# Last mixture-of-experts layer of a graph network: gated results added into a table in DRAM by accumulating transfers, instead of gathered in the last norm

## The chip, the cores and the metric

The kernel runs on one core of a Trainium2 chip. The metric is the device time of one execution in microseconds; lower is better.

## The reference, cut to what matters

Four pairs of layers (a graph layer, then a feed-forward layer) run over 3125 nodes of 256 features, each with a residual and a layer norm ahead of it. The change touches the last feed-forward layer, a mixture of 16 experts of which each node uses 2:

```python
def _L3_ffn_ref(x, gate_w, gate_b, w1, b1, w2, b2, gamma, beta):   # here x is layernorm(x)
    gate_logits = x @ gate_w + gate_b                              # 16 experts
    topk_vals, topk_idx = jax.lax.top_k(gate_logits, 2)
    topk_w = jax.nn.softmax(topk_vals, axis=-1)
    h = jax.nn.relu(jnp.einsum('bsh,ehf->bsef', x, w1) + b1)       # 256 -> 512
    expert_out = jnp.einsum('bsef,efh->bseh', h, w2) + b2          # 512 -> 256
    sel = jnp.take_along_axis(expert_out, topk_idx[:, :, :, None], axis=2)
    moe = jnp.sum(topk_w[..., None] * sel, axis=2)
    y = x + moe
    mu = jnp.mean(y, axis=-1, keepdims=True); var = jnp.var(y, axis=-1, keepdims=True)
    return (y - mu) / jnp.sqrt(var + EPS) * gamma + beta
...
    x = x + _L3_ffn_ref(_layernorm(x, axis=-1)[None], ...)[0]      # the output
```

## The kernel before, in words

All nodes live in SBUF as 125 partitions by 25 tiles of 256 floats: `x` the residual, `y` the normalised rows. The program is a chain of phases, each with its own semaphores, and a phase starts when all engines have left the one before. The last four are:

1. `L3f_norm` and `L3f_router` make `y`, the one-hot picks `one` and `two` and their gates `w_one` and `w_two`.
2. `L3f_send` (`send_to_experts`). VectorE works out a slot for each of the 6250 (node, pick) pairs in a table in DRAM sorted by expert, in which every expert begins at a multiple of 256 rows (`PAIR_TILE`); 16 experts make 40 tiles of 256 rows. GpSimd then issues 50 indirect DMAs (25 tiles of nodes, 2 picks), each of which scatters 125 rows of 1 KB from `y` to their slots (L1626). Slots that no pair takes keep the zeros that were written long before, in the phase `degrees`.
3. `L3f` (`run_experts`) loops over the 40 tiles with two buffers of everything (h = t mod 2). TensorE's step t is written out by hand: layer 0 of tile t (L1729), turning the rows of tile t+1 (L1713, transposes), then the output layer of tile t-1 (L1740). ScalarE copies the turned rows and applies the hidden bias and ReLU (L1775, L1783). VectorE adds the output bias out of PSUM (L1823, in `finish`). ScalarE's queue stores the result of each tile to `results_by_expert` (L1788). SP loads everything, in one order, each behind its wait: in `load_tile(t)` the first layer's weights and bias (L1683, L1686), the rows of tile t+1 (L1674), the last layer's weights and bias (L1695, L1697). The last layer's weights wait for `written`, which VectorE raises when the tile two earlier has its bias, so SP's queue follows VectorE around the loop.
4. `L3f_last` (`last_norm`). GpSimd gathers for each tile of nodes the two result rows of every node (L1853, 50 indirect DMAs into a ring of 4 buffers). VectorE first adds beta to all of `x` (L1887), then for each tile adds the two gathered rows, weighted by the gates, into `y` (L1863) and takes its statistics (L1226); after every four tiles (a "quad") come seven small operations (L1233 to L1239), a square root on ScalarE, and the normalisation, gamma and residual of the quad before (L1893 to L1899). SP stores each quad (L1921).

The same `send_to_experts` and `run_experts` serve the first mixture (`L0f`, 6 experts), which keeps its way of working: its results are gathered by the next norm.

Elsewhere in the program accumulating indirect DMAs build the adjacency tables (`Chain.run`, L735, 128 elements of 2 or 4 bytes each, with `compute_op=ALU.add`), in windows of four DMAs. In `degrees` SP blanks the tables in DRAM (L878) in pieces of up to 3125 words a lane, spread over the windows of that chain.

Of the kernel before, what the change touches and what calls it, by code (L numbers as in the profile page):

```python
# [16 lines left out]
P = 125  # L17
# [1527 lines left out]
def send_to_experts(nc, name, c, a, y, one, two, slots, expert_of, table, numbering=None):  # L1545
# [14 lines left out]
    with Phase(nc, name) as ph:  # L1560
        step, counted, ready, set_ = (ph.sem(x) for x in ("dve_step", "counted", "slots_ready", "constants_set"))
        totals = ph.sem("totals_ready")
        sent = c["pool_dma"]
# [8 lines left out]

        @block.vector
        def _(dve):
            st = Steps(dve, step)
            tt = dve.tensor_tensor
            st.then(tt(both, one, two, ALU.add))
# [21 lines left out]
            dve.wait_ge(set_, 4)  # L1599
# [3 lines left out]
            st.then(dve.tensor_scalar(expert_of, exp_f, float(e - 1), 1.0, ALU.min, ALU.mult))  # L1603
            if numbering is not None:
                numbering.count(dve)
# [10 lines left out]
        @block.gpsimd  # L1616
        def _(pool):
            pool.iota(index_i, pattern=[[1, tiles]], base=0, channel_multiplier=0).then_inc(set_, 1)  # L1618
            pool.memset(before, 0.0).then_inc(set_, 1)
            pool.wait_ge(set_, 2)  # L1620
            pool.affine_select(out=before, in_=before, compare_op=ALU.is_ge, fill=1.0, base=0,
                               pattern=[[-1, LANES]], channel_multiplier=1).then_inc(set_, 2)
            pool.wait_ge(ready, 1)
            for t in range(NT):
# [8 lines left out]
def run_experts(nc, name, c, a, table, expert_of, hidden, last, out_table, func, beside=None, numbering=None):  # L1633
# [12 lines left out]
    xs = [a.take(2, D) for _ in range(2)]  # L1646
# [4 lines left out]
    rows_out = out_table[0:tiles * PAIR_TILE, :].rearrange("(t s p) d -> t p s d", p=LANES, s=2)  # L1651
    with Phase(nc, name) as ph:
# [10 lines left out]
        stored = [ph.sem(f"results_stored{h}") for h in range(2)]  # L1663
        ps_t = ph.psum("t", [LANES, DK, PAIR_TILE])
# [7 lines left out]
        def _(sp):  # L1672
# [3 lines left out]
            def load_tile(t, h, more=True):  # L1676
# [12 lines left out]
                if more:  # L1689
                    sp.wait_ge(turned, t + 1)  # L1690
                    load_rows(t + 1, 1 - h)
# [77 lines left out]
        def _(act):  # L1769
# [37 lines left out]
            step(tiles - 1, 1, more=False)  # L1807
            store(tiles - 1, 1)
            for h in range(2):
                act.wait_ge(stored[h], 16 * turns + 16)  # L1810

        @block.vector
        def _(dve):
            dve.sem_inc(written, 2)
            for h in range(2):
                dve.sem_inc(stored[h], 16)

# [54 lines left out]
def last_norm(nc, name, a, combine, x, y, gamma, beta, out):  # L1872
# [3 lines left out]
    g, b = a.take(D, rows=P), a.take(D, rows=P)  # L1876
    with Phase(nc, name) as ph:
        loaded, step, asked, rooted, ready, stored = (
            ph.sem(s) for s in ("loaded", "dve_step", "root_asked", "root_ready", "quad_ready", "stored"))
        block = ph.block()  # L1880
        combine.begin(ph, block)

        @block.vector
        def _(dve):
            st = Steps(dve, step)
            dve.wait_ge(loaded, 32)
            st.then(dve.tensor_tensor(x, x, across(b, NT), ALU.add))  # L1887
# [27 lines left out]
        def _(sp):  # L1915
            sp.dma_start(g, gamma.unsqueeze(0).to_broadcast([P, D])).then_inc(loaded, 16)
            sp.dma_start(b, beta.unsqueeze(0).to_broadcast([P, D])).then_inc(loaded, 16)
# [5 lines left out]

        combine.finished()
# [698 lines left out]
def residual_layers(nc, w, out):  # L2623
# [11 lines left out]
    pair_rows = dram("rows_by_expert", (PAIR_ROWS, D))  # L2635
    pair_results = dram("results_by_expert", (PAIR_ROWS, D))

    with ExitStack() as ctx:
# [5 lines left out]
        def node(at, rows=P):  # L2644
# [35 lines left out]
                [lanes(pair_rows), lanes(starts_table)], [ends])  # L2680
# [25 lines left out]
        def sparse_experts(name, e, a, spare, one, two, w_one, w_two, target, hidden, last_layer, func,  # L2706
                           beside=None, numbering=None):
# [4 lines left out]
            send_to_experts(nc, name + "_send", c, spare, y, one, two, slots, expert_of, pair_rows, numbering)  # L2712
            at = a.at
            run_experts(nc, name, c, a, pair_rows, expert_of, hidden, last_layer, pair_results, func, beside,
                        numbering)
            a.at = at
            return Combine(c, a, pair_results[0:pair_tiles(e) * PAIR_TILE, :], slots, w_one, w_two, target)
# [85 lines left out]

        layer_norm(nc, "L3f_norm", c, arena, x, y, yt, known=row_stats)
# [7 lines left out]
        combine = sparse_experts("L3f", 16, a, Arena(arena, LATER_AT, YT_AT), one, two, w_one, w_two, y,  # L2812
                                 [(w["L3_ffn_w1"], w["L3_ffn_b1"])], (w["L3_ffn_w2"], w["L3_ffn_b2"]), ACT.Relu)
        last_norm(nc, "L3f_last", a, combine, x, y, w["L3_ffn_gamma"], w["L3_ffn_beta"], out)
# [58 lines left out]
```

## Time and profile before

| | us |
|---|---|
| median of 3 runs | 4879.02 (4871.96 to 4885.55) |
| profiled execution | 4879.46 |
| its span | 4877.7 |
| TensorE / VectorE / GpSimd busy, share of the span | 71% / 40% / 52% |
| phase `L3f_send`, from 4349 | about 92 |
| phase `L3f` (experts) | about 325 |
| phase `L3f_last`, to the end | about 111 |

The program is a chain of phases, so the busy shares of the span say little: each phase has to be read by itself, in its own stretch. A timeline row reads: start, duration, engine, line, operation, output<-input, times, and in brackets the idle time before it with what ended it. SPq, ACTq and POOLq are the instructions with which an engine issues a DMA.

### The profile page before, as it was taken

The numbers are of one execution on the slowest core, as the hardware profiler recorded it, in microseconds if no ns is written. First come the engines' busy times: TensorE is split into PE (matmuls) and PEld (weight loads), VectorE is DVE, ScalarE is ACT, GpSimd is POOL, SyncE is SP. The second block draws the span as 40 slices with busy tenths as digits, with TensorE's granted clock in tenths as the row PEclk, the third lists the DMA queues.
The fourth block names the chain that finished last, engine by engine and source line by source line (L and its number), as shares of the span: only waits on it lengthen the run. The fifth ranks groups of instructions, "written<-read, shape, count | busy, mean of one in ns | idle before, by whom it ended". The sixth has DMA issues, their size and how long they took to land. (4 is left out here: it accounts for less than half of the span.)

```text
span 4877.7 us, 42137 instructions
## 1 busy us (share of the span) xinstructions
PE 3445.7 (71%) x14988; PEld 2415.1 (50%) x14988; DVE 1947.9 (40%) x3610; ACT 674.2 (14%) x1219; POOL 2536.6 (52%) x1927
## 2 busy tenths in 40 slices
PE   3534000798889719679898999899999539955990
PEld 3423000344334517568755445788655328844880
DVE  8977000232334576540185850335121273330006
ACT  0000000001445403200022001000233210001330
POOL 2887888566667566367650047783577600022005
PEclk9999999999999859889999999999899869967995
DMA  8223454452221228644201430244112114305663
GB/s 334 1 12 94 118 131 91 138 147 50 18 18 1 34 58 216 161 134 151 79 19 75 154 110 5 90 148 129 30 35 57 38 59 174 144 27 150 220 214 89
DMA packets 410810, 482.11 MB, mean 99 GB/s; under 512 B 230004, under 2 KB 340996, under 8 KB 399514
## 3 DMA queue, kind: packets, MB, share of 16 engines
q1 hardware_dynamic: 201260, 332.04, 20.4%
q0 software_dynamic: 170368, 33.97, 9.3%
q10 hardware_dynamic: 39016, 113.93, 6.2%
q8 instruction: 100, 1.64, 0.1%
q14 instruction: 66, 0.54, 0.0%
HBM read 343.22 MB, written 136.23 MB: 98 GB/s over the span
## 5 line engine op out<-in xcount | busy, mean ns | idle before, releaser
L375 POOL DMA_INDIRECT attention_edges_by_digit<-arena x562 | 611.1, 1087 | 566.5 <-DVEq L368 338.3
L735 POOL DMA_INDIRECT edge_weights<-arena x392 | 657.4, 1677 | 371.6 <-DMA edge_weights<-arena 206.7
L735 POOL DMA_INDIRECT edge_counts<-arena x392 | 631.3, 1611 | 224.9 <-issue 135.2
L1055 DVE TENSOR_TENSOR arena<-arena 128x2500 f32<-128x2500 uint16 (+2 forms) x128 | 346.2, 2704 | 595.7 <-PE L0g_sum_sum L990 182.5
L990 PE MATMUL L0g_sum_sum<-arena 125*128 125x500 f32 (+1 forms) x700 | 266.5, 542 | 416.1 <-DVE arena L1055 416.1
L1418 PE MATMUL L0g_mlp_out<-arena 128*128 128x500 f32 (+1 forms) x1008 | 385.2, 545 | 55.5 <-DVE arena L1372 43.0
L990 PEld LDWEIGHTS L0g_sum_sum<-arena 125*128 125x128 f32 x700 | 125.2, 191 | 553.0 <-DVE arena L1055 416.2
L2423 POOL DMA_INDIRECT arena<-gat_src_rows,arena x282 | 271.8, 964 | 157.0 <-issue 157.0
L1853 POOL DMA_INDIRECT arena<-results_by_expert,arena x100 | 131.6, 1316 | 418.6 <-issue 412.8
L1418 PEld LDWEIGHTS L0g_mlp_out<-arena 128*128 128x128 f32 x1008 | 182.0, 192 | 258.6 <-issue 246.0
L994 PE MATMUL L2g_sum_sum<-arena 125*125 125x256 f32 x1250 | 273.0, 382 | 11.1 <-DVE arena L1055 11.1
L994 PE MATMUL L3g_sum_sum<-arena 125*125 125x256 f32 x1250 | 272.2, 381 | 11.0 <-DVE arena L1055 11.0
L994 PE MATMUL L1g_sum_sum<-arena 125*125 125x256 f32 x1250 | 272.0, 381 | 10.6 <-DMA arena<-edge_weights 10.6
L990 PE MATMUL L2g_sum_sum<-arena 125*128 125x500 f32 (+1 forms) x700 | 265.6, 541 | 12.3 <-DVE arena L1055 12.3
L994 PEld LDWEIGHTS L2g_sum_sum<-arena 125*125 125x125 f32 x1250 | 236.6, 189 | 47.4 <-DVE arena L1055 11.5
L994 PEld LDWEIGHTS L3g_sum_sum<-arena 125*125 125x125 f32 x1250 | 236.1, 189 | 47.1 <-DVE arena L1055 11.4
L994 PEld LDWEIGHTS L1g_sum_sum<-arena 125*125 125x125 f32 x1250 | 236.0, 189 | 46.6 <-DMA arena<-edge_weights 11.0
L1618 POOL IOTA arena<- 1x30 int32 (+1 forms) x2 | 0.3, 153 | 452.0 <-ACTq L141 448.3
L820 DVE TENSOR_TENSOR arena<-equal_t,arena 128x2048 bf16<-128x2048 f32 x98 | 223.9, 2285 | 5.9 <-DVE arena L838 4.9
L2253 PE MATMUL L2f_gat_sums_out<-arena 128*125 128x256 f32 x800 | 203.7, 397 | 0.0
L990 PEld LDWEIGHTS L2g_sum_sum<-arena 125*128 125x128 f32 x700 | 125.2, 191 | 152.0 <-issue 137.6
L2266 PE MATMUL L2f_gat_sums_hidden<-arena 128*128 128x500 f32 (+1 forms) x448 | 177.1, 549 | 3.3 <-DMA arena<-in_L_ffn_W 3.3
(440 smaller groups left out, 5161.2 us busy)
## 6 DMA issues: line engine op xcount, KB each, us to landing
arena<-edge_counts SPq DMA_DIRECT2D x240, 625.0 KB, 4.8
arena<-in_L_ffn_w SPq DMA_DIRECT2D x84, 512.0 KB, 4.5
edge_weights<-arena ACTq DMA_DIRECT2D x25, 1562.5 KB, 5.3
edge_counts<-arena ACTq DMA_DIRECT2D x24, 1562.5 KB, 34.5
arena<-edge_weights SPq DMA_DIRECT2D x30, 1250.0 KB, 5.5
arena<-in_L_ffn_expert_w SPq DMA_DIRECT2D x90, 256.0 KB, 3.1
arena<-rows_by_expert SPq DMA_DIRECT2D x70, 256.0 KB, 3.7
results_by_expert<-arena ACTq DMA_DIRECT2D x70, 256.0 KB, 4.4
```

The lines of the kernel that those rows point to most:

```text
L375: pool.indirect_dma_start(table, bass.IndirectOffsetOnAxis(ap=self.slot[k][:, t:t + 1].bitcast(U32), axis=0), self.rec[k][:, t:t + 1], Non ...
L735: pool.indirect_dma_start(self.tables[k], bass.IndirectOffsetOnAxis(ap=self.idx[:, t:t + 1].bitcast(U32), axis=0), self.val[:, t:t + 1], N ...
L820: tt(eq[:, h, 0:WIN * WIN * LANES].rearrange("p (t f) -> p t f", t=WIN), across(ps_t[:, h, :], WIN), over(edges.idx_f[:, w * WIN:w * WIN + ...
L990: last = pe.matmul(ps[:, h, m, 0:cols], rows[:, s, m * LANES:(m + 1) * LANES], now[0:P, at:at + cols], start=start, stop=stop)
L994: last = pe.matmul(ps[0:P, h, j, 0:D], now[0:P, at + j * P:at + (j + 1) * P], rows[:, s, :], start=start, stop=stop)
L1055: dve.tensor_tensor(cells[:, k % n_f, 0:w], raw[:, k % n_raw, 0, 0:w], raw[:, k % n_raw, 1, 0:w], ALU.add).then_inc(converted, 1)
L1418: last = pe.matmul(ps[:, fo, 0:cols], w[:, k, fo * LANES:(fo + 1) * LANES], rhs[:, k, at:at + cols], start=(i == 0), stop=(i == len(parts) ...
L1618: pool.iota(index_i, pattern=[[1, tiles]], base=0, channel_multiplier=0).then_inc(set_, 1)
L1853: pool.indirect_dma_start(self.rows[:, t % RING, i, :], None, self.table, bass.IndirectOffsetOnAxis(ap=self.slots[:, i, t:t + 1].bitcast(U ...
L2253: last = pe.matmul(out, self.h[:, g % 2, m, j * P:(j + 1) * P], self.w2[x % 2][:, m, :], start=False, stop=(m == self.m - 1))
L2266: last = pe.matmul(self.ps_h[:, u % 4, 0:cols], self.w1[x % 2][:, k, m * LANES:(m + 1) * LANES], self.yt[:, k, at:at + cols], start=(k == ...
L2423: pool.indirect_dma_start(to, None, table, bass.IndirectOffsetOnAxis(ap=at.bitcast(U32), axis=0))\
```

## The change

The results of the last mixture are no longer stored by expert and gathered by node. A table `rows_and_results` in DRAM (`totals`, one row per node, one row ahead of them, and 256 spare rows behind) is filled with `y` while the slots are worked out, by one transfer of 3.2 MB on SP's queue. The scattered rows are two words longer (1032 bytes): word 256 carries the node's number in `totals`, word 257 the gate. `y` is kept in SBUF with a stride of 258 words for that, and the scatter is done pick by pick: 25 indirect DMAs with the first gates, a wait until these have landed, VectorE copies in the second gates, and 25 more.

In the experts' loop VectorE reads both words of every row out of the loaded tile (`tag`, four small operations), adds the bias as before, and multiplies by the gate (`gated`). GpSimd issues two accumulating indirect DMAs a tile, 128 rows of 1 KB each, that add the results into `totals`. Each tile's two wait until the two of the tile before have landed; rows that hold no pair go to spare rows. ScalarE's stores are gone. SP loads the rows of tile t+1 only once the words of tile t-1 have been read. In VectorE's order the words of a tile are read behind the bias and gate of the tile before.

The last norm loads `totals` quad by quad with plain transfers and has neither gathers nor weighted additions. Adding beta to `x` moves into the phase `L3f_send`, behind the copy of the second gates. The tables to be blanked in `degrees` become `rows_by_expert` (now 30 tiles of 256 rows), the new `tagged_rows_by_expert` (40 tiles, 258 words a row), the spare rows, and `starts_table` as before.

```diff
@@ send_to_experts
+                sp.dma_start(tags.beta[0], tags.beta[1].unsqueeze(0).to_broadcast([P, D])).then_inc(beta_loaded, 16)
+                sp.dma_start(tags.totals[1:N + 1, :].rearrange("(t p) d -> p t d", p=P), y).then_inc(kept, 16)
+                sp.wait_ge(kept, 16)
...
+                st.done(dve.tensor_scalar_mul(tags.wide[:, :, D], c["reach"], 1.0 / SOURCES))
+                st.done(dve.tensor_copy(tags.wide[:, :, D + 1], tags.gates[0]))
...
+                st.done(dve.tensor_copy(tags.pads, tags.pads_i))
+                dve.wait_ge(tags.sent, 16 * NT)
+                dve.tensor_copy(tags.wide[:, :, D + 1], tags.gates[1]).then_inc(gates_set, 1)
+                dve.wait_ge(beta_loaded, 16)
+                st.then(tt(tags.x, tags.x, across(tags.beta[0], NT), ALU.add))
...
+                for i in range(2):
+                    if i:
+                        pool.wait_ge(gates_set, 1)
+                    for t in range(NT):
+                        pool.indirect_dma_start(
+                            table, bass.IndirectOffsetOnAxis(ap=slots[:, i, t:t + 1].bitcast(U32), axis=0),
+                            tags.wide[:, t, :], None).then_inc(tags.sent, 16)
+                pool.wait_ge(tags.sent, 32 * NT)
@@ run_experts, SP: load_tile
                 if more:
                     sp.wait_ge(turned, t + 1)
+                    if tags is not None:
+                        sp.wait_ge(read, t + 1)
                     load_rows(t + 1, 1 - h)
@@ run_experts, ScalarE
-                if before:
+                if before and tags is None:
                     store(t - 1, 1 - h)
@@ run_experts, GpSimd
+                def add(t, h, waits=True):
+                    pool.wait_ge(written, t + 3)
+                    if waits:
+                        pool.wait_ge(tags.added, t * 32)
+                    for s in range(2):
+                        pool.indirect_dma_start(
+                            tags.totals, bass.IndirectOffsetOnAxis(ap=node_at[h][:, s:s + 1].bitcast(U32), axis=0),
+                            res[h][:, s, :], None, compute_op=ALU.add).then_inc(tags.added, 16)
@@ run_experts, VectorE
+                dve.sem_inc(read, 1)
+                def tag(t, h, turn):
+                    dve.wait_ge(rows[h], turn * 16 + 16)
+                    dve.tensor_scalar(pad[h], xs[h][:, :, D], 0.5, None, ALU.is_lt).then_inc(step, 1)
+                    dve.tensor_copy(gate[h], xs[h][:, :, D + 1]).then_inc(step, 1)
+                    dve.wait_ge(step, t * 4 + 2)
+                    dve.tensor_tensor(pad[h], pad[h], tags.pads, ALU.mult).then_inc(step, 1)
+                    dve.wait_ge(step, t * 4 + 3)
+                    dve.tensor_tensor(node_at[h], pad[h], xs[h][:, :, D], ALU.add).then_inc(step, 1)
+                    dve.wait_ge(step, t * 4 + 4)
+                    dve.sem_inc(read, 1)
+                def gated(t, h, turn, more=True, waits=True):
+                    dve.wait_ge(last_weights[h], turn * 32 + 32)
+                    dve.wait_ge(last_done, t + 3)
+                    if waits:
+                        dve.wait_ge(tags.added, (t - 1) * 32)
+                    dve.tensor_tensor(res[h], ps_o[:, h, :, :], across(bl_sb[h], 2), ALU.add).then_inc(biased, 1)
+                    dve.wait_ge(biased, t + 1)
+                    dve.tensor_tensor(res[h], res[h], over(gate[h], D), ALU.mult).then_inc(written, 1)
+                    if more:
+                        if waits is not None:
+                            dve.wait_ge(tags.added, t * 32)
+                        tag(t + 1, 1 - h, turn + h)
@@ last_norm
-            st.then(dve.tensor_tensor(x, x, across(b, NT), ALU.add))
...
-                row_statistics(dve, st, y, stats, mean, root, spare, range(first, first + n),
-                               lambda t: combine.add(dve, t)).then_inc(asked, 1)
+                dve.wait_ge(summed[q], 16)
+                row_statistics(dve, st, y, stats, mean, root, spare, range(first, first + n)).then_inc(asked, 1)
...
+            of = totals[1:N + 1, :].rearrange("(t p) d -> p t d", p=P)
+            for q, (t, n) in enumerate(quads()):
+                sp.dma_start(y[:, t:t + n, :], of[:, t:t + n, :]).then_inc(summed[q], 16)
@@ the calls
+    tagged_rows = dram("tagged_rows_by_expert", (PAIR_ROWS, D + 2))
+    totals = dram("rows_and_results", (N + 1 + 2 * LANES, D))
...
-                [lanes(pair_rows), lanes(starts_table)], [ends])
+                [lanes(pair_rows), lanes(tagged_rows), lanes(totals[N + 1:N + 1 + 2 * LANES, :]), lanes(starts_table)], [ends])
```

## Rows read from the trace of the kernel before

**Rows 1.** Stretches of the experts' phase and the last norm, with clock and DMA.
```profile
core 0: us, PE busy (x) PEld busy (x) DVE busy (x) ACT busy (x) POOL busy (x), PEclk, DMA share, GB/s
4442.00:4766.00 324.00, 304.44 (x1440) 257.36 (x1440) 27.68 (x40) 96.20 (x200) 0.00 (x0) 0.99 0.68 211
4766.00:4878.00 112.00, 0.00 (x0) 0.00 (x0) 74.81 (x171) 2.73 (x8) 69.79 (x50) 0.51 0.33 89
```

**Rows 2.** Timeline of one step of the experts' loop.
```profile
4500.81 3.73 PE L1729 MATMUL L3f_h<-arena 128*128 128x256 f32 x16
4500.85 0.69 DVE L1823 TENSOR_TENSOR arena<-L3f_o,arena 128x512 f32<-128x512 f32 x1 [7.37 <-PE L3f_o L1740]
4501.69 0.37 SPq L1695 DMA_DIRECT2D arena<-in_L_ffn_w  x1
...
4504.38 0.60 PE L1713 MATMUL L3f_t<-ident,arena 128*128 128x128 f32 x4
...
4504.67 0.38 SPq L1683 DMA_DIRECT2D arena<-in_L_ffn_w  x1
...
4505.86 0.37 SPq L1674 DMA_DIRECT2D arena<-rows_by_expert  x1
4508.58 0.69 DVE L1823 TENSOR_TENSOR arena<-L3f_o,arena 128x512 f32<-128x512 f32 x1 [7.03 <-PE L3f_o L1740]
...
4509.24 3.73 PE L1729 MATMUL L3f_h<-arena 128*128 128x256 f32 x16 [0.79 <-DMA arena<-in_L_ffn_b]
```

**Rows 3.** Timeline: VectorE's output additions 0 and 38, and the next phase's start.
```profile
4461.21 0.69 DVE L1823 TENSOR_TENSOR arena<-L3f_o,arena 128x512 f32<-128x512 f32 x1 [99.79 <-PE L3f_o L1740]
...
4759.60 0.69 DVE L1823 TENSOR_TENSOR arena<-L3f_o,arena 128x512 f32<-128x512 f32 x1 [6.71 <-PE L3f_o L1740]
...
4766.31 0.35 SPq L1916 DMA_DIRECT2D arena<-in_L_ffn_gamma  x1
```

**Rows 4.** Timeline: the first load of rows, on idle queues, and its reader.
```profile
4440.90 0.39 SPq L1674 DMA_DIRECT2D arena<-rows_by_expert  x1
...
4443.63 1.12 PE L1713 MATMUL L3f_t<-ident,arena 128*128 128x128 f32 x4 [91.70 <-DMA arena<-rows_by_expert]
```

**Rows 5.** DMA issues in the experts' phase: count, KB each, median us to landing.
```profile
arena<-in_L_ffn_w SPq DMA_DIRECT2D x80, 512.0 KB, 4.3
...
arena<-rows_by_expert SPq DMA_DIRECT2D x39, 256.0 KB, 3.7
```

**Rows 6.** GpSimd's scatters in the send phase: busy, mean ns of one, idle before.
```profile
L1626 POOL DMA_INDIRECT rows_by_expert<-arena x50 | 59.5, 1190 | 27.0 <-issue 18.1 <-DVEq L1597 8.9
```

**Rows 7.** The same scatters as DMA issues: count, median us to landing.
```profile
rows_by_expert<-arena POOLq DMA_INDIRECT x50, 3.7
```

**Rows 8.** Timeline: the addition of beta, and the gather issued beside it.
```profile
4770.64 6.83 DVE L1887 TENSOR_TENSOR arena<-arena 125x6400 f32<-125x6400 f32 x1 [6.98 <-DMA arena<-in_L_ffn_beta]
4771.20 7.35 POOL L1853 DMA_INDIRECT arena<-results_by_expert,arena  x1 [0.30 <-issue]
```

**Rows 9.** VectorE's groups in the last norm: busy, mean ns of one, idle before.
```profile
L1863 DVE SCALAR_TENSOR_TENSOR arena<-arena 125x256 f32<-125x256 f32 x50 | 24.2, 484 | 21.5 <-DMA arena<-results_by_expert,arena 20.5
...
L1235 DVE TENSOR_TENSOR arena<-arena 125x4 f32<-125x4 f32 x6 | 1.0, 169 | 0.2
```

**Rows 10.** Timeline of accumulating DMAs beside the first mixture's experts: first of two windows.
```profile
1868.47 1.81 POOL L735 DMA_INDIRECT edge_weights<-arena  x1 [1.75 <-DMA edge_weights<-arena]
...
1892.08 1.54 POOL L735 DMA_INDIRECT edge_weights<-arena  x1 [4.98 <-DMA edge_weights<-arena]
```

**Rows 11.** Timeline of the same DMAs beside 1.5 MB clears, and after `degrees`.
```profile
86.57 1.55 POOL L735 DMA_INDIRECT edge_counts<-arena  x1 [17.19 <-DMA edge_counts<-arena]
...
882.40 1.55 POOL L735 DMA_INDIRECT edge_weights<-arena  x1 [18.91 <-issue]
```

**Rows 12.** Ten us of the first mixture's experts, columns as in rows 1.
```profile
1920.00:1930.00 10.00, 6.83 (x25) 4.90 (x24) 7.79 (x18) 3.53 (x8) 5.83 (x4) 0.83 0.86 235
```

**Rows 13.** Timeline: half a matmul group within these ten us.
```profile
1925.39 3.40 PE L1729 MATMUL L0f_h<-arena 128*128 128x256 f32 x8 [2.54 <-DMA arena<-in_L_ffn_expert_b]
```

More of the change, by code:

```diff
@@ L1542, with __init__, send_to_experts @@
 assert PAIR_ROWS * D // LANES % ZEROS == 0
-def send_to_experts(nc, name, c, a, y, one, two, slots, expert_of, table, numbering=None):
+class Tags:
+    def __init__(self, nc, ctx, a, wide, gates, totals, x, beta):
+        self.pads, self.pads_i = a.take(2), a.take(2, dtype=I32)
+        self.wide, self.gates, self.totals, self.x, self.beta = wide, gates, totals, x, beta
+        self.sent = ctx.enter_context(nc.semaphore("tagged_rows_sent"))
+        self.added = ctx.enter_context(nc.semaphore("tagged_results_added"))
+def send_to_experts(nc, name, c, a, y, one, two, slots, expert_of, table, numbering=None, tags=None):
     e = one.shape[2]
@@ L1630, in _, with run_experts @@
             sent.finished(0, 2 * NT)
-def run_experts(nc, name, c, a, table, expert_of, hidden, last, out_table, func, beside=None, numbering=None):
+def run_experts(nc, name, c, a, table, expert_of, hidden, last, out_table, func, beside=None, numbering=None, tags=None):
     e, _, f = hidden[0][0].shape
@@ L1645, in run_experts @@
     bl_sb = [a.take(D) for _ in range(2)]
-    xs = [a.take(2, D) for _ in range(2)]
+    xs = [a.take(2, D if tags is None else D + 2) for _ in range(2)]
+    if tags is not None:
+        node_at, gate, pad = [a.take(2, dtype=I32) for _ in range(2)], [a.take(2) for _ in range(2)], [a.take(2) for _ in range(2)]
     xt = [a.take(DK, PAIR_TILE) for _ in range(2)]
@@ L1663, in run_experts @@
         stored = [ph.sem(f"results_stored{h}") for h in range(2)]
+        read, biased, step = ph.sem("tags_read"), ph.sem("results_biased"), ph.sem("dve_step")
         ps_t = ph.psum("t", [LANES, DK, PAIR_TILE])
@@ L1807, in _ @@
             step(tiles - 1, 1, more=False)
+            if tags is not None:
+                return
             store(tiles - 1, 1)
@@ L1810, in _ @@
                 act.wait_ge(stored[h], 16 * turns + 16)
+        if tags is not None:
+            @block.gpsimd
+            def _(pool):
+                def add(t, h, waits=True):
[6 more added lines that the diff above has]
+                            res[h][:, s, :], None, compute_op=ALU.add).then_inc(tags.added, 16)
+                for t in range(tiles):
+                    add(t, t % 2, t > 0)
+                pool.wait_ge(tags.added, 32 * tiles)
         @block.vector
@@ L1816, in _ @@
                 dve.sem_inc(stored[h], 16)
+            if tags is not None:
+                dve.sem_inc(read, 1)
[21 more added lines that the diff above has]
+                        tag(t + 1, 1 - h, turn + h)
+                tag(0, 0, 0)
+                gated(0, 0, 0, waits=None)
+                gated(1, 1, 0, waits=False)
+                with dve.Fori(1, turns - 1) as i:
+                    for h in range(2):
+                        gated(i * 2 + h, h, i)
+                gated(tiles - 2, 0, turns - 1)
+                gated(tiles - 1, 1, turns - 1, more=False)
+                return
             def finish(t, i, h):
@@ L1869, in finished, with last_norm @@
             self.fetched.finished(h, 2 * len(range(h, NT, RING)))
-def last_norm(nc, name, a, combine, x, y, gamma, beta, out):
+def last_norm(nc, name, a, totals, x, y, gamma, out):
     stats = a.take(NT, 6, rows=P)
     mean, root, spare = (a.take(NT, rows=P) for _ in range(3))
-    g, b = a.take(D, rows=P), a.take(D, rows=P)
+    g = a.take(D, rows=P)
     with Phase(nc, name) as ph:
@@ L1879, in last_norm @@
             ph.sem(s) for s in ("loaded", "dve_step", "root_asked", "root_ready", "quad_ready", "stored"))
+        summed = [ph.sem(f"totals_loaded{q}") for q in range(len(quads()))]
         block = ph.block()
-        combine.begin(ph, block)
         @block.vector
@@ L2706, in sparse_experts @@
         def sparse_experts(name, e, a, spare, one, two, w_one, w_two, target, hidden, last_layer, func,
[L2707 removed]
+                           beside=None, numbering=None, tags=None):
             slots = spare.take(2, NT, rows=P, dtype=I32)
             expert_of = spare.take(pair_tiles(e), rows=1, dtype=I32)
[L2712 removed]
+            send_to_experts(nc, name + "_send", c, spare, y, one, two, slots, expert_of,
+                            tagged_rows if tags else pair_rows, numbering, tags)
             at = a.at
[L2714 to L2715 removed]
+            run_experts(nc, name, c, a, tagged_rows if tags else pair_rows, expert_of, hidden, last_layer, pair_results,
+                        func, beside, numbering, tags)
             a.at = at
+            if tags:
+                return None
             return Combine(c, a, pair_results[0:pair_tiles(e) * PAIR_TILE, :], slots, w_one, w_two, target)
@@ L2811, in residual_layers @@
         a.at = at
-        combine = sparse_experts("L3f", 16, a, Arena(arena, LATER_AT, YT_AT), one, two, w_one, w_two, y,
-                                 [(w["L3_ffn_w1"], w["L3_ffn_b1"])], (w["L3_ffn_w2"], w["L3_ffn_b2"]), ACT.Relu)
-        last_norm(nc, "L3f_last", a, combine, x, y, w["L3_ffn_gamma"], w["L3_ffn_beta"], out)
+        beta = a.take(D, rows=P)
+        tags = Tags(nc, ctx, a, wide, (w_one, w_two), totals, x, (beta, w["L3_ffn_beta"]))
+        sparse_experts("L3f", 16, a, Arena(arena, LATER_AT, YT_AT), one, two, w_one, w_two, y,
+                       [(w["L3_ffn_w1"], w["L3_ffn_b1"])], (w["L3_ffn_w2"], w["L3_ffn_b2"]), ACT.Relu, tags=tags)
+        last_norm(nc, "L3f_last", a, totals, x, y, w["L3_ffn_gamma"], out)
 def inverse(nc, name, degree, inv, first, c=None, inv_row=None):
```

26 lines of the change are left out of this document (19 added, 7 removed).

## The prediction

> **What bounds the kernel now.** The program is a chain of phases, so I read the busy shares by stretch first, to see which engine sets each phase. The experts' phase is TensorE's: busy 304 of 324 us at full clock, with the DMA engines at 68% and GpSimd idle. In the last norm no engine is full: VectorE is busy 75 of 112 us, GpSimd 70 [rows 1]. Next comes the timeline of one step of the experts' loop, for the slack of each load: TensorE goes from layer 0 (4500.81) to the turn (4504.38) to the output, whose end lets VectorE start at 4508.58. Then the groups of the last norm, for what the gathers cost VectorE. Then the accumulating and scattering DMAs elsewhere in the trace, since the experts' phase has none.
>
> The loop's period is the distance of VectorE's output additions 0 and 38: (4759.60 - 4461.21) / 38 = 7.85 us [rows 3]. The sum is made against the profiled execution (4879.46 us, span 4877.7), which is 0.4 us above the median of the runs. The runs spread over 0.28%, so 0.3%, 14.6 us, is about what can be told from no change.
>
> **Last norm: what goes.** VectorE loses the 50 weighted additions, 24.2 us, the 20.5 us in which it waited for gathers [rows 9], and the addition of beta, 6.8 us [rows 8]: 51.5 us. It can't start before the first quad of `totals` is there, 500 KB: loads of 512 KB landed in 4.3 us [rows 5]. Before, its first work also came 4.3 us after the phase began (4766.31 to 4770.64) [rows 3, 8], waiting for beta; so that costs nothing more. The other six loads hide behind the statistics and normalisation of the quads before, which stay as they are: what is left of the phase is 111.4 - 4.3 - 51.5, some 56 us for 3.2 MB. Without that cover the loads would be about 15 us. Term: -51.5.
>
> **Send phase.** Two small operations come ahead of the slots, 0.4 us: one of this kind takes 0.17 us and 0.03 of idle time ahead of it [rows 9]. The store of `y` to `totals`, 3.2 MB, lies beside slot work of 10 us and then beside scatters that GpSimd spaces at 1.5 us (1.19 and 0.30 idle) [rows 6]; they last 75 us, so it is long over. The wait in the middle: a scatter lands 3.7 us after its issue began [rows 7], 2.5 us after its end; then VectorE's copy and GpSimd's start, 0.6 us, in place of 0.3 us: +2.8. Then beta. Beside that addition an indirect DMA took 7.35 us in place of 1.2, to one us past the addition's end [rows 8]. The same addition is now put beside the scatters, which set this phase's end: +6.1. The Trainium skill, "SBUF — State Buffer", section "Who interferes with whom", infers that a `tensor_tensor` takes only the shared read side and leaves descriptor writing alone; by that the term would be 0 and the total 6 us lower. The row goes the other way, and I follow the row. The bounds are 0 and 6.8, the whole addition. The longer rows (1032 bytes) go at GpSimd's pace, not the DMA's. Term: +9.3.
>
> **The experts' loop.** Three edits are hidden: ScalarE's stores leave a queue that nobody waits on; the accumulates start on an idle GpSimd; the gate's multiplication (as long as the bias, 0.69 us) runs on an engine that is idle 7 of 7.85 us [rows 2]. The fourth is not. Call S the moment when the output of tile t-2 is done and VectorE starts on it. The rows of tile t+1 are turned right behind layer 0 of tile t, at S + 3.5 (4500.85 to 4504.38). Before, their load was issued long ahead: the one at 4505.86 serves the turn a step later [rows 2]. Now it needs the two words of tile t-1, which VectorE reads only behind the bias and gate of tile t-2. From S: bias 0.69, gate 0.69, four small operations at 0.20 [rows 9], the new waits between them about 0.2, together 2.4; SP answers VectorE in 0.15 (addition's end 4501.54 to 4501.69) [rows 2], so the load goes out at S + 2.55. It lands in 2.73 us on idle queues (4440.90 to 4443.63) [rows 4] and in a median of 3.7 in the loop behind the weights [rows 5]. Its queue is now empty, since the first layer's weights went out half a step before; but the accumulates' two times 128 KB move beside it. I take the middle, 3.2: the turn starts at S + 5.75. From the turn's start to VectorE's next start it is 4.20 (4504.38 to 4508.58). The period becomes 9.95, with the bounds 9.45 and 10.45. Behind the waiting SP stand the last layer's weights and the next first layer's. The latter were issued 3.0 us behind the former (4501.69 to 4504.67) and reached TensorE 4.6 us after issue (4509.24) [rows 2]: now S + 2.55 + 0.5 + 3.0 + 4.6 = S + 10.6, 0.7 after layer 0 could begin, while the turn behind it has 5.75 - 3.5 = 2.2 us to spare. So they don't add. Tiles 3 to 39 are held, 37 of them: 37 x (9.95 - 7.85) = +77.7; bounds +59 and +96.
>
> **Can the accumulates keep up?** An accumulating DMA of 128 elements takes GpSimd 1.54 us to issue, and beside the first mixture's experts (same loop, same traffic) the wait behind the last issue's end was 1.75 to 4.98 us [rows 10]. A row of 1 KB instead of 4 bytes: the plain scatters of 1 KB land 2.5 us after their issue's end, 0.8 over the 1.7; more below than above is excluded only by the small size there, so the bounds are 1.7 and, with the highest wait and twice that addition, 6.6; I take 4.5. A tile's cycle is then start 0.3, two issues and the gap 3.4, landing 4.5: 8.2 us, under 9.95. It decides from a landing of 6.25 us on. No cost in the loop. Where it shows is the end: before, the next phase began 6.7 us after addition 38 (4759.60 to 4766.31) [rows 3]. Now 38's results are ready at +1.45, its DMAs issued by +5.15, landed by +9.65; tile 39's follow, 0.3 + 3.4 and 3.3 in a quiet machine: +16.6. Term: +9.9.
>
> **Clearing.** 14 pieces instead of 8 are blanked in `degrees`, 8.2 MB more. That phase ends with the accumulating chain (the row at 882.40), and beside back-to-back clears a window landed only after 17 us [rows 11]. Spread over 480 us I take 0, bounds 0 and +18 (one such wait).
>
> **Sum.** -51.5 + 9.3 + 77.7 + 9.9 = +45: 4879.5 + 45 = 4925 us.
>
> **Rivals.**
> *The accumulates are slow.* For: nothing in the trace accumulates 1 KB, each tile's pair waits for the last, and VectorE waits for them ahead of the words. Against: the waits in rows 10. At a landing of 8 us the period is 11.7: 37 x 3.85 = +142, the end +7 more: +117 in all, 4996.
> *The clock drops.* TensorE will idle about 2 us in each step. In the first mixture, after an idle time of 2.54 us, 8 matmuls took 3.40 us, 425 ns each as at 1.2 GHz, and the ten us had a mean clock of 0.83 [rows 12, 13]; the group of 16 in 3.73 is at 2.4 GHz. If every output group ran at the low level, 3.6 us a step more: 37 x 3.6 = +133, 5058. Against: it is one stretch there, and the other waits are shorter than that one. "TensorE: Matmul & The Clock Gate" of the Trainium skill, Part 1, has the clock held low until activity releases it; that speaks for this rival where idle time grows.
> *The load isn't late (faster).* If the words' reading ends, and the load lands, within the 3.5 us of layer 0, SP's wait costs nothing and only -51.5 + 9.3 + 9.9 = -32 is left: 4847. The point is a chain of 3.5 us against my 5.75; two additions of 0.69, four operations and a landing of 2.73 are 5.0 without any waits. What speaks for it is only that I read the order of VectorE's work from the code.
> *Nothing to tell.* The period ends between 8.3 and 9.1, so that loop and norm cancel: within 14.6 us. That asks for a chain of under 4.9.
>
> **Numbers.** The forecast's own case (period 9.2 to 10.7, clearing up to its bound) 0.66; slow accumulates 0.13; clock 0.07; not late 0.07; no difference 0.07. Faster by over 0.3%: 0.07; within: 0.07; slower: 0.86. The own case reaches from about 4896 to 4960; the range for 8 in 10 takes in the slow accumulates up to a landing of about 8.5 and leaves out the other three: 4888 to 5010.
>
> **What would show it.** In the experts' phase TensorE waits 1.5 to 2.5 us ahead of the turn (L1713's line) in nearly every step, released by the DMA of the tagged rows; that load is issued right behind VectorE's small operations; the period is near 9.95, the phase near 410 us. GpSimd shows 80 DMAs, and idle time ahead of each pair. The send phase is near 101 us with one scatter of 7 us, the last norm near 60 with no GpSimd. The prediction fails if TensorE's wait ahead of the turn is absent or short, if GpSimd's wait is for its own DMAs, or if `degrees` grows.

## The result, and the profile after

Before: 4875.49 us, median of 4 runs (4868.79 to 4885.55). After: 4912.02 us, median of 4 (4910.99 to 4923.88). Ratio 1.0081, 95% interval 1.0062 to 1.0100: slower by 36.5 us, where the forecast was 45 more.

The two profiled executions don't differ in the changed stages alone. When the last layer's first norm begins its transposes, the one of after is already 13.8 us ahead (4293.3 against 4307.1 us), 12.0 of them gained around one unchanged stage of layer 2. In the experiments below this point lay between 19 us ahead of before and 8 us behind it, though nothing in them touches what comes earlier. So the terms are compared from that norm to the end of the span: 570.6 us before, 617.4 after, +46.8. I call this the last part.

First the stretches of the experts' phase and the last norm, columns as in [rows 1]:

```profile
4439.00:4848.50 409.50, 322.14 (x1440) 263.38 (x1440) 74.47 (x240) 98.85 (x200) 124.32 (x80) 0.95 0.68 167
4848.50:4910.70 62.20, 0.00 (x0) 0.00 (x0) 41.37 (x120) 2.73 (x8) 0.00 (x0) 0.50 0.31 105
```

The phase grew from 324 to 409.5 us, TensorE's busy time in it only from 304 to 322; the norm shrank from 112 to 62 and lost GpSimd. Next the timeline of one step, to be laid beside [rows 2] (L1898 is the bias addition, L1773 layer 0, L1757 the turn, L1716 the rows load):

```profile
4505.74 0.69 DVE L1898 TENSOR_TENSOR arena<-L3f_o,arena 128x512 f32<-128x512 f32 x1 [7.42 <-PE L3f_o L1784]
4506.47 0.69 DVE L1900 TENSOR_TENSOR arena<-arena 128x512 f32<-128x512 f32 x1
...
4507.50 3.72 PE L1773 MATMUL L3f_h<-arena 128*128 128x256 f32 x16 [1.80 <-DMA arena<-in_L_ffn_b]
4507.53 0.16 DVE L1889 TENSOR_TENSOR arena<-arena 128x2 int32<-128x2 f32 x1
4507.97 0.37 SPq L1716 DMA_DIRECT2D arena<-tagged_rows_by_expert  x1
4508.51 0.37 SPq L1739 DMA_DIRECT2D arena<-in_L_ffn_w  x1
...
4510.84 0.38 SPq L1725 DMA_DIRECT2D arena<-in_L_ffn_w  x1
...
4511.07 0.60 PE L1757 MATMUL L3f_t<-ident,arena 128*128 128x128 f32 x4
...
4515.27 0.69 DVE L1898 TENSOR_TENSOR arena<-L3f_o,arena 128x512 f32<-128x512 f32 x1 [7.57 <-PE L3f_o L1784]
```

The rows load leaves 2.23 us behind the start of the addition, right behind the last small operation. But TensorE's wait of 1.80 us stands ahead of layer 0, not ahead of the turn. The waits of the phase say the same (engine, line, what it waited for: us in total, times, longest):

```profile
POOL rows_and_results L1866 <- DVE arena L1900: 256.2, 37, 25.7
...
PE L3f_t L1757 <- DMA arena<-tagged_rows_by_expert: 115.2, 10, 101.8
...
DVE arena L1898 <- DMA rows_and_results<-arena: 59.0, 8, 7.5
PE L3f_h L1773 <- DMA arena<-in_L_ffn_b: 56.7, 32, 3.3
```

Of the 115.2 us, 101.8 is the wait for the first tile; the turn waited 13.4 us in 9 steps, layer 0 56.7 us in 32. GpSimd waited for VectorE, so the accumulates mostly kept up. The 59.0 us that VectorE's addition is said to have waited for them are a tie: those 8 additions, like the others up to tile 37, began 0.04 to 0.14 us behind the end of TensorE's output. The DMA issues (count, KB each, median us to landing), against [rows 5]:

```profile
arena<-in_L_ffn_w SPq DMA_DIRECT2D x79, 512.0 KB, 5.1
arena<-tagged_rows_by_expert SPq DMA_DIRECT2D x39, 258.0 KB, 2.9
...
rows_and_results<-arena POOLq DMA_INDIRECT x80, 5.8
```

The rows land sooner than before (3.7), the weights later (4.3). The additions 0 and 38, and the next phase, against [rows 3]:

```profile
4457.39 0.69 DVE L1898 TENSOR_TENSOR arena<-L3f_o,arena 128x512 f32<-128x512 f32 x1 [16.72 <-PE L3f_o L1784]
```
```profile
4830.35 0.69 DVE L1898 TENSOR_TENSOR arena<-L3f_o,arena 128x512 f32<-128x512 f32 x1 [8.44 <-PE L3f_o L1784]
...
4840.23 1.55 POOL L1866 DMA_INDIRECT rows_and_results<-arena  x1 [0.30 <-issue]
4848.54 0.33 SPq L2016 DMA_DIRECT2D arena<-rows_and_results  x1
```

The period is 372.96 / 38 = 9.81 us, and the next phase begins 18.2 us behind addition 38, before 6.7. The send, against [rows 8]:

```profile
4386.28 0.19 DVE L1628 COPY arena<-arena 125x25 f32<-125x25 f32 x1 [38.31 <-DMA tagged_rows_by_expert<-arena]
4386.36 6.82 DVE L1630 TENSOR_TENSOR arena<-arena 125x6400 f32<-125x6400 f32 x1
4386.77 7.48 POOL L1658 DMA_INDIRECT tagged_rows_by_expert<-arena  x1 [3.80 <-DVE arena L1628]
4394.55 1.18 POOL L1658 DMA_INDIRECT tagged_rows_by_expert<-arena  x1 [0.31 <-issue]
```

From the send's first matmul to the experts' first turn: 92.7 us before, 102.9 after.

### The profile page after: what moved, and what is told of

It reads as the page before. It is cut to its first block and busy times, and to the rows that moved or that the text cites. A ratio compares the mean times of both kernels' runs of the same rounds, so it can differ in the third digit from the quotient of the medians.

```text
span 4910.7 us, 42551 instructions
## 1 busy us (share of the span) xinstructions
PE 3448.8 (70%) x14988; PEld 2407.8 (49%) x14988; DVE 1967.0 (40%) x3764; ACT 676.6 (14%) x1219; POOL 2602.8 (53%) x1958
## 5 line engine op out<-in xcount | busy, mean ns | idle before, releaser
L1866 POOL DMA_INDIRECT rows_and_results<-arena x80 | 124.3, 1554 | 284.0 <-DVE arena L1900 256.2
L994 PEld LDWEIGHTS L1g_sum_sum<-arena 125*125 125x125 f32 x1250 | 236.4, 189 | 46.7 <-DMA arena<-edge_weights 10.7
L1773 PE MATMUL L3f_h<-arena 128*128 128x256 f32 x640 | 162.3, 410 | 57.4 <-DMA arena<-in_L_ffn_b 56.7
```

Source lines behind the costliest of these rows:

```text
L994: last = pe.matmul(ps[0:P, h, j, 0:D], now[0:P, at + j * P:at + (j + 1) * P], rows[:, s, :], start=start, stop=stop)
L1773: done = pe.matmul(ps_h[s][:, m, 0:PAIR_TILE], w_sb[s][h][:, k, m * LANES:(m + 1) * LANES], of[:, k, :], start=(k == 0), stop=(k == ins[s] ...
L1866: pool.indirect_dma_start(tags.totals, bass.IndirectOffsetOnAxis(ap=node_at[h][:, s:s + 1].bitcast(U32), axis=0), res[h][:, s, :], None, c ...
```

## The experiments

The period in this section is the mean over all 39 distances of the 40 additions, from one row of each trace: before 7.74 us, after 9.65. "Last part" is as above.

**e1: the words read early.** VectorE reads the words of tile t+2 ahead of the addition of output t; ring of four for gate and node. The wait for the accumulates of tile t-1, which stood ahead of the words, goes with it; the one for t-2 moves ahead of them.

```diff
 def gated(t, k, turn, more=True, waits=True):
+    if waits:
+        dve.wait_ge(tags.added, (t - 1) * 32)
+    if more:
+        tag(t + 2, (k + 2) % 4, turn + 1)
     ... addition, gating ...
-    if more:
-        if waits is not None:
-            dve.wait_ge(tags.added, t * 32)
-        tag(t + 1, 1 - h, turn + h)
```

> VectorE reads the words of tile t+2 ahead of the addition of output t, into a ring of four, instead of those of tile t+1 behind it; nothing else changes. Theory A (SP's wait for the words, which are read only behind the gating, delays the rows load and what is queued behind it on SP): the read is off the loop, the period falls from 9.81 us to between 7.85 (before) and 8.2 (the cycle of the accumulating transfers as I summed it), 38 periods give 61 to 74 us back: 4838 to 4851 us, and TensorE's waits ahead of layer 0 go. Theory B (the accumulating transfers, by their cycle or by what they do to the other transfers, or the extra work of VectorE, hold the loop): the period stays above 9.4 us, 4896 us or more.

Measured: 4873.14 us, ratio to before 0.9996 (0.9980 to 1.0012); period 8.44, last part 571.0 us, 46.4 less than after. That is 22 us above theory A's range and as far below B's: what the early read takes away was the larger part, 1.21 of the 1.91 us; 0.7 stayed. The edit takes away two things, the words' place behind the gating and their wait for an accumulate; e12 below asks which. GpSimd now often waits for its own landings:

```profile
POOL rows_and_results L1867 <- DMA rows_and_results<-arena: 135.4, 25, 6.9
POOL rows_and_results L1867 <- DVE arena L1905: 84.2, 14, 26.0
...
PE L3f_h L1773 <- DMA arena<-in_L_ffn_b: 40.4, 27, 2.9
```

**e2: no accumulates.** Leaves out the 80 transfers and the waits for them, words read late as in after.

> Leaves out all 80 accumulating transfers of the experts' phase and the waits for them (so the last norm sees the rows without the results); rows still carry their words, VectorE still reads them behind the gating. Theory A (the wait for the words): the loop keeps a period of 9.3 to 9.8 us; only the end gives back its 8 to 11 us, and at most some 10 more come from shorter waits: 4885 to 4904 us. Theory B (the accumulates' cycle, or their 80 times 128 KB read and written beside the loads): the period falls to 7.9 us, 73 us less and the end's 11: about 4828 us.

Measured: 4878.74 us, 1.0015 (1.0000 to 1.0030); period 9.02, last part 580.3. B's 4828 is far off, A's range of times is missed by 6 us. A's period of 9.3 to 9.8 goes with the 9.81 over 38 distances; over these it is 9.17 here, missed by 0.13. With the accumulates gone, the wait stands ahead of the turn in every step (30 in 280 us), where the prediction had put it, and a step in the middle of the loop takes 9.2 us:

```profile
DVE arena L1885 <- PE L3f_o L1784: 225.2, 31, 7.6
...
PE L3f_t L1757 <- DMA arena<-tagged_rows_by_expert: 33.5, 30, 1.6
```

**e5: both.** e1's early read and e2's omission.

> The early read of the words (e1) and no accumulating transfers nor waits for them (the norm sees the rows without the results). With e1 (period 8.44 us), e2 (9.0), the kernel after (9.8) and before (7.85) it fills the table of two by two. If the wait for the words and the accumulates are the only two causes in the loop: period 7.85 us, 39 x 0.6 = 23 us and some 9 us of the end less than e1: about 4841 us. Rival, the added VectorE work or the 258 KB rows cost something of their own: period 8.1 or more, 4852 us or more.

Measured: 4837.26 us, 0.9915 (0.9896 to 0.9933); period 7.99, last part 539.6, 31.4 less than e1. The time is the one forecast for two causes alone (4841), yet the period lies 0.25 us above that of before, as the rival had it in part. The table of two by two, in periods:

| | words early | words late |
|---|---|---|
| no accumulates | 7.99 (e5) | 9.02 (e2) |
| accumulates | 8.44 (e1) | 9.65 (after) |

Late words cost 1.03 us alone, accumulates 0.45 alone, both 1.66: 0.18 more than the sum. 0.25 is left between e5 and before. Each entry is one traced execution.

**e4: the suspected wait made longer.**

```diff
     dve.wait_ge(step, t * 8 + 4)
+    for n in range(4):
+        dve.tensor_tensor(spare[h], pad[h], xs[h][:, :, D], ALU.add).then_inc(step, 1)
+        dve.wait_ge(step, t * 8 + 5 + n)
     dve.sem_inc(read, 1)
```

> Four more dependent small VectorE operations (like the last of the four) stand ahead of the signal that the words are read. Theory A: the signal comes 4 x 0.20 = 0.8 us later in each of 38 periods, the period grows to 10.6 us, the time by 30 us: 4942 us. Theory B (something else holds the loop and the words have slack): within 5 us of 4912 us.

Measured: 5017.22 us median of 4, ratio 1.0313 (1.0253 to 1.0373). The four times go with their granted clocks: 4963.23 us at 0.919, 4992.68 at 0.911, 5041.75 at 0.900, 5047.90 at 0.901, so the median is a measure of the clock as much as of the edit. The two short ones are 1.018 and 1.024 of before, and only the shortest was traced. It has a period of 10.88: +1.23, not +0.8. The words have no slack, as A says, but the size is missed: the load went out 3.02 us behind the addition, 0.79 later, and the turn began at 6.6 in place of 5.3 (medians), so the load also took longer to its reader.

**e3: the rows load issued by ScalarE**, waits unchanged.

> The rows load moves from SP's queue to ScalarE's, with the same two waits (turned and read) ahead of it, so that the weights no longer stand behind the wait for the words. Theory A1 (rows load alone holds the loop; the weights only wait with it): rows still go out 2.2 us behind the addition and are there at 5.3, the turn's way to the next addition is 4.2: period 9.5, 4900 us, with TensorE's waits now ahead of the turn and not ahead of layer 0. Theory A2 (the weights queued behind it are what holds): layer 0 is on time, the period falls below 8.6 us, 4866 us or less. ScalarE's wait may hold its first ReLU of each step by about 1 us, which the other units cover.

Measured: 5093.09 us, 1.0445 (1.0422 to 1.0469), period 14.3. Both theories missed by far, and the trace tells why:

```profile
4648.12 0.37 SPq L1737 DMA_DIRECT2D arena<-in_L_ffn_w  x1
...
4648.80 0.38 ACTq L1837 DMA_DIRECT2D arena<-tagged_rows_by_expert  x1
...
4655.29 1.12 PE L1755 MATMUL L3f_t<-ident,arena 128*128 128x128 f32 x4 [5.39 <-DMA arena<-tagged_rows_by_expert]
```

The load still went out 2.23 us behind the addition, but took 6.5 us to the turn, not 3.1. On SP's queue it stands ahead of 640 KB of last-layer weights; here they were issued 0.7 us before it. In the 2.6 us behind its issue 0.5 MB moved on SP's queue and not one packet of the rows; then the rows shared the time with SP's and the accumulates' packets. The output behind such a wait mostly began at the low clock (0.50 granted from 4655.3 to 4658.5 us): 503 ns a matmul in the mean, not 378, which is 2 us of the 4.65 by which the period grew. So losing the place ahead of the weights cost the rows 3.4 us. Whether a load on ScalarE's queue is slower by itself, and what the weights gain from leaving the wait, this run can't tell.

**e6, e7: what in the accumulates costs?** Both on e1. e6 drops `compute_op=ALU.add`: rows overwrite. e7 adds the results of odd tiles to a second table that the norm leaves out, so that a tile's transfers wait for those two tiles back.

> The early read (e1), and the 80 transfers write their rows in place of adding them (no reading of the table; results are overwritten, so sums are not those of the reference); chain and waits stay. Theory C (it is the doubled traffic of an accumulate that delays the weights, 5.9 us from issue in place of 4.8): period 7.9 to 8.1 us, about 4855 us. Rival D (any indirect transfer of 128 KB does it, or the chain of two issues and a landing): period 8.3 to 8.5 us, 4868 to 4875 us.

> The early read (e1), and the results of odd tiles are added to a second table (left out of the norm), so that the transfers of a tile wait only for those two tiles back: the chain of issues and landing has 16 us in place of 8. Theory C (traffic): the weights land as late as in e1, period 8.3 to 8.5 us, the time of e1 (4873 us) less at most 5 us at the end. Rival D (the chain's cycle of 1.85 + 6.0 us and more sets the pace): period 7.9 us, 4850 us.

Measured: e6 4865.89 us, 0.9979 (0.9964 to 0.9994), period 8.43, last part 568.8; e7 4868.11, 0.9984 (0.9971 to 0.9997), 8.38, 565.8. The reading of the table (without it the issue takes 0.96 us in place of 1.55, the landing 4.8 in place of 6.0) and the chain of landings don't set the pace: without them the last part is 2 and 5 us shorter, of the 31 between e1 and e5. What e1, e6 and e7 share is 256 KB a step in indirect transfers, and layer 0 waits about as long in each (33.2, 30.9 and 29.4 us in the same 280 us; e5 22.9). That it is their traffic which makes the biases late is what is left, not something that a run varied.

**e8: the send mended**, on e1. The beta addition opens the experts' phase, and the second gates are written for 20 tiles while the last 5 of the first round still go.

```diff
-dve.wait_ge(tags.sent, 16 * NT)
-dve.tensor_copy(tags.wide[:, :, D + 1], tags.gates[1]).then_inc(gates_set, 1)
-dve.wait_ge(beta_loaded, 16)
-st.then(tt(tags.x, tags.x, across(tags.beta[0], NT), ALU.add))
+dve.wait_ge(tags.sent, 16 * HEAD)      # HEAD = 20
+dve.tensor_copy(tags.wide[:, 0:HEAD, D + 1], tags.gates[1][:, 0:HEAD]).then_inc(gates_set, 1)
+dve.wait_ge(sent_rest, 16 * (NT - HEAD))
+dve.tensor_copy(tags.wide[:, HEAD:NT, D + 1], tags.gates[1][:, HEAD:NT]).then_inc(gates_set, 1)
```

> The early read (e1), the beta addition moved from the send to the start of the experts' phase, where VectorE waits for the first tile, and the second gates written for the first 20 tiles while the last 5 of the first round of scatters still go, so that GpSimd does not wait in between. The send should give back 6.1 us (no scatter stalled beside the addition) and about 2.8 us (no wait): the first turn of the experts 9 us earlier than in e1, 4864 us, the difference from before -9 us (0.998). Rival: the addition, 6.8 us, now delays the words of the first tile or meets GpSimd there, and nothing or only 3 us is gained: 4870 to 4873 us.

Measured: 4858.80 us, 0.9967 (0.9954 to 0.9980); last part 561.1, 9.9 less than e1, as forecast. From the send's first matmul to the first turn 90.9 us.

**e9: the last weights released by the bias addition**, on e8.

```diff
 sp.wait_ge(last_done, t + 1)
-sp.wait_ge(written, t + 1)
+sp.wait_ge(biased if tags is not None else written, t + 1)      # and the same in TensorE's output
```

> e8, and the load of the last layer's weights (SP) and the next output (TensorE) wait for the bias addition, which is the last to read those buffers, in place of the gating that follows it. In e8, as in e5, that load went out 1.56 us behind the addition, before 0.84 us. If this lateness is the 0.25 us that e5's period (7.99) kept over the kernel before (7.74, mean over 39 steps), the period falls from 8.44 to 8.2 and the time by some 10 us: 4849 us, ratio to before 0.995. Rival: the load's time has slack, and the rest is the weights' slower landing beside the accumulates: 4859 us as e8.

Measured: 4856.17 us, 0.9934 (0.9916 to 0.9953), the fastest version that computes the reference; period 8.18, last part 549.5, 11.6 less than e8. The gating stood ahead of the signal that frees the last layer's buffers. The 0.26 us are as much as the 0.25 left in e5; that they are the same was not run, since e9 keeps the accumulates.

**e10, e12: the words released sooner, still behind the gating.** On after: one copy of both words, which signals SP, ahead of the arithmetic. e12 adds the ring of four and drops the wait for the accumulates of t-1 ahead of it.

```diff
-dve.tensor_scalar(pad[h], xs[h][:, :, D], 0.5, None, ALU.is_lt).then_inc(step, 1)
-dve.tensor_copy(gate[h], xs[h][:, :, D + 1]).then_inc(step, 1)
+dve.tensor_copy(words[h], xs[h][:, :, D:D + 2]).then_inc(read, 1)
```

> The kernel after, with one copy of both words (2 a row) ahead of the node's arithmetic, and that copy signals SP: the same work, one signal some 0.6 us earlier. Theory A, with the slope of the run with four more operations (0.8 us later made a period 1.2 us longer): the period falls from 9.65 by 0.6 to 0.9 us (mean over 39 steps), the time by 23 to 35 us: 4877 to 4889 us, about the time of before. Rival: the words' late read is not what counts below some lateness, but the accumulates: over 4900 us.

> The kernel with the words copied first (e10), and a ring of four for words and node numbers, so that the read of the words of tile t+1, still behind the gating of output t, no longer waits for the landing of the accumulates of tile t-1 (only the addition waits, for those of t-2). Theory A (e10 lost because the earlier rows load slowed the accumulates from 5.7 to 7.2 us, so that the words' read met their landing in 19 of 37 tiles and passed the delay on): with that wait gone the period falls from e10's 9.98 us (mean over 39) to between 8.8 and 9.3, 1.028 times less: 25 to 45 us less than e10, ratio to before 1.003 to 1.007. Rival E (e10 lost to the clock, 433 ns a layer 0 matmul in place of 397, and to the accumulates' own chain at GpSimd, which stays): ratio to before 1.010 or more.

Measured: e10 4943.61 us, 1.0123 (1.0102 to 1.0143), period 9.98, last part 631.0; e12 4939.76, 1.0143 (1.0122 to 1.0165), 9.94, 628.4. Both slower than after, against theory A. In e12 the rows load left 1.72 us behind the addition in every step, 0.5 sooner, as meant; in e10 so in under half of them, in the rest at 1.8 to 3.1 us, since there the words still waited for the accumulates, as in this one of e10 (the load at 2.26):

```profile
4617.56 0.69 DVE L1898 TENSOR_TENSOR arena<-L3f_o,arena 128x512 f32<-128x512 f32 x1 [6.77 <-DMA rows_and_results<-arena]
...
4619.70 5.41 PE L1773 MATMUL L3f_h<-arena 128*128 128x256 f32 x16 [2.28 <-DMA arena<-in_L_ffn_b]
```

Two things grew. The accumulates landed in 7.2 us in place of 5.8 (6.7 in e12), issued close to the rows load, and GpSimd waited for them 17 times in place of 3. And of the 39 groups of layer 0 behind the first, 16 in e10 and 16 in e12 took over 5 us in place of 3.7; in after 7, in e11 6, in before, e1 and e2 none (the first group is slow in all). In after each of these is 1.69 us longer. Layer 0's mean matmul in 280 us is 433 ns in e10, 431 in e12 and 402 in after: 31 ns x 16 is 0.5 us a step, more than the 0.33 by which e10's period grew. So the clock took more than the sooner load gave; and even without it e10 gains 0.2 us where theory A had 0.6 to 0.9. e12 shows that the wait ahead of the words was not the cause. What makes the landings slower is open.

**e11: after again**, beside e9 and e10.

> The kernel after, unchanged, beside the two others and before on the same chip: 4912 us, 1.008 of before, if the 14 us by which its profiled run was ahead of before when the last layer's first norm began are chance of the earlier stages' clock and not the change's; the time from that norm's first transpose to the end is the change's own, 617 us against 571 us.

Measured: 4927.51 us, 1.0082 (1.0062 to 1.0102), last part 617.2, period 9.65. The lead at the norm is gone (2.0 us behind before), the last part is the same: the 13.8 us were chance.

## Why the prediction was right, step by step

| term, us | forecast | measured |
|---|---|---|
| last norm | -51.5 | 111.4 to 62.2: -49.2 |
| send | +9.3 | 92.7 to 102.9: +10.2 |
| loop | +77.7 | 38 x (9.81 - 7.85) = +74.5 |
| end of the phase | +9.9 | 18.2 - 6.7 = +11.5 |
| clearing | 0 | 0 |
| sum | +45 | +46.8 (last part) |

The medians differ by less, 36.5 us at first and 43.9 beside e11. The 570.6 us are those of one execution of before; how much its last part varies I haven't seen.

**Last norm: right**, 2.3 us less gained. The first load took 6.95 us to VectorE's first work (4848.54 to 4855.49), not 4.3: that is the difference, to 0.4 us.

**Send: right in its parts.** The wait was 3.80 us in place of 0.3, forecast 3.1. The scatter beside the addition took 7.48 us in place of 1.19: +6.3, forecast 6.1. e8 took both away and gained 9.9. The Trainium skill, "SBUF — State Buffer", section "Who interferes with whom", infers that a `tensor_tensor` leaves descriptor writing alone, which the prediction cited; the two rows, before and after, show it holding the DMA. The same section has a `tensor_tensor` with both inputs in SBUF, as this one, contend with GpSimd's reads from there, and the scatter's slots lie in SBUF: the rows agree with that sentence, but don't show which access it was.

**Loop: the sum right, its make-up wrong.** The chain up to the load is as summed (2.23 against 2.55), and it lands in 2.9 (3.2): the turn could begin at 5.1, forecast 5.75, which alone gives 9.3. Four steps failed.
- "So they don't add", of the weights behind SP's wait. They went out 2.87 us behind the rows load and reached TensorE in 5.86 (4510.84 to 4516.70), not in 4.6. So the wait stands ahead of layer 0 (56.7 us, the turn's 13.4). My sign for the loop, a wait ahead of the turn in nearly every step, is seen in e2 and, with a later load, in e3 and e4, not in after: by the forecast's own test the mechanism of the loop failed there, though its number held.
- Accumulates: "No cost in the loop". They keep up, as forecast, and cost all the same: 0.45 us a step alone (e1 against e5), and they go with what layer 0 waits for: the 2 KB of its biases, last behind its weights, land in 5.1 us in e1, 4.0 in e5, 3.7 in before. I had given the 256 KB a share in the rows' landing only.
- The gating "runs on an engine that is idle". It also stands ahead of the signal for the last weights: 0.26 us (e9 against e8).
- The clock, put at nothing in the sum and taken as a rival that slows every output group. It slowed 7 groups of layer 0 by 1.69 us each: 12 us of the 74.5, or (402 - 383) x 16 = 0.3 us a step; e1 and e2, each with one cause gone, have none of it.

In 39 steps: late words 40 us, accumulates 18, both together 7 more, gating 10: sum 75. The clock's 12 us arise only where both causes meet (no slow group in e1, e2 and e5) and are more than those 7: at full clock the two would cost a little less together than one by one. My 77.7 put all of it on the words. That it came near is luck: two overestimates (0.32 us of the chain to the load, 0.3 to 0.4 of its landing; e2's step is 2.23 + 2.8 + 4.2 = 9.2, not 9.95) made up for what I had left out.

**End: right**, +1.6. Those of tile 38 had landed by +8.03, forecast 9.65; from there it was 10.2 us to the next phase, of them 8.3 behind the start of the last issue, forecast 7.0 and 4.85.

**Clearing: right.** `degrees` ends with a wait of 18.73 us, before 18.91 [rows 11].

**Rivals.** Slow accumulates: their landing was 5.8 from issue, 4.3 behind its end, forecast 4.5. The clock: not as priced (+133), but there, at 12 us. After a wait of 1.80 us layer 0 took 3.72 us (the row at 4507.50), in another step of after 5.41:

```profile
4566.27 5.41 PE L1773 MATMUL L3f_h<-arena 128*128 128x256 f32 x16 [2.12 <-DMA arena<-in_L_ffn_b]
```

From 4566.3 to 4569 us 0.50 of the clock was granted (1.2 GHz), from 4570 on all of it (2.4 GHz); in the wait ahead it was still full. In the whole phase it was 0.95, before 0.99 [rows 1]. Against this rival the forecast had one stretch of the first mixture, whose other waits are shorter than its 2.54 us. Shorter waits don't exclude it: the seven slow groups here came behind waits of 1.86 to 2.33 us. Nor does the length of the wait tell by itself, for behind waits of 2.00, 2.07 and 3.33 us in the same trace layer 0 took its 3.7 us. e3, e10 and e12 show the cost growing once waits lengthen. A load that isn't late: excluded by e1.

**A slip in the range.** The forecast's own case, a period of 9.2 to 10.7 us with clearing up to its bound, ends at 4971 us by its own terms, not at 4960.

## What to carry to other kernels

A load that must wait for a reader of its buffer inherits that reader's place in its engine's order. Read small words out of a double buffer ahead of the long work of the tile before, not behind it: here that was worth 46 us. Half a microsecond sooner but still behind it gained nothing (e10, e12). With the send and the buffer release mended the change turns from +0.8% to -0.7% (e9). Ask of every operation put ahead of a signal who waits for that signal, and of every transfer put beside a loop whose loads land later.

## What the runs showed of the hardware that I had not expected

- Place in a queue was worth more than a queue of its own: 258 KB reached its reader in 3.1 us ahead of 640 KB on SP's queue (after), in 6.5 us from ScalarE's when SP had issued the weights 0.7 us before (e3).
- An indirect transfer that adds and one that writes cost the loop nearly the same (8.44 and 8.43 us), though GpSimd's issue is 1.55 us against 0.96 and the landing 6.0 against 4.8.
- Sending a load 0.5 us sooner made a loop 0.33 us longer a step (e10), with accumulates landing 1.4 us later and 16 groups of layer 0 in place of 7 begun at the low clock.
